# A first layer's bias moved from TensorE products to ScalarE's bias operand, and first layers two tiles ahead

**Profile.** How to read it: one execution, slowest core, us unless ns; L and a number is a source line. 1 busy time by engine, 2 the same in 40 slices (tenths; PEclk the granted TensorE clock), 3 DMA queues, 4 the chain that set the end, 5 groups by cost and what they waited for, 6 DMA issues and landing times. The chain is left out here.

```text
span 1534.2 us, 38788 instructions
## 1 busy us (share of the span) xinstructions
PE 1242.6 (81%) x13015; PEld 877.2 (57%) x13083; DVE 1118.5 (73%) x2562; ACT 918.3 (60%) x2561; POOL 882.9 (58%) x996
## 2 busy tenths in 40 slices
PE   5899999999999689989887389992549989886590
PEld 2566666666666455555554279982525556554580
DVE  6998989989896377787876546653858787885474
ACT  3887878888788366666664234432536666664343
POOL 3867766767676545567778635553543334454264
PEclk9999999999999899999998689995979999998795
DMA  4444434343220232222210122245132222110434
GB/s 166 155 153 152 156 140 162 145 149 110 74 82 28 71 74 59 51 60 72 56 48 29 43 63 79 73 99 116 42 97 64 58 53 58 50 35 11 118 97 113
DMA packets 157476, 132.74 MB, mean 87 GB/s; under 512 B 61846, under 2 KB 115397, under 8 KB 157283
## 3 DMA queue, kind: packets, MB, share of 16 engines
q1 hardware_dynamic: 149284, 116.22, 25.0%
q0 software_dynamic: 6656, 11.94, 2.4%
q10 hardware_dynamic: 1344, 2.10, 0.6%
HBM read 45.54 MB, written 44.45 MB: 59 GB/s over the span
## 5 line engine op out<-in xcount | busy, mean ns | idle before, releaser
L870 DVE TENSOR_REDUCE cross_negmax<-cross_scores 128x4 f32<-128x512 f32 x256 | 174.8, 686 | 63.6 <-PE cross_scores L510 62.1
L1460 POOL TENSOR_TENSOR own_pn<-own_p,own_recip 128x512 f32<-128x512 f32 x128 | 133.4, 1042 | 122.5 <-DVE own_recip L1514 120.0
L1468 POOL TENSOR_TENSOR own_qk_sum<-own_straight,own_swapped 128x512 f32<-128x512 f32 x128 | 172.2, 1345 | 38.3 <-DMA own_swapped<-own_crossed 33.5
L636 ACT ACTIVATE cross_pt<-cross_scoresT 128x512 f32<-128x512 f32 x256 | 152.3, 596 | 58.1 <-PE cross_scoresT L523 57.6
L1408 ACT ACTIVATE own_p<-own_scores,own_negmax 128x128 f32<-128x128 f32 x512 | 182.4, 376 | 6.3 <-DVE own_negmax L1520 6.3
L762 POOL TENSOR_TENSOR cross_less<-cross_addmask,cross_negmax 128x512 bf16<-128x512 bf16 x128 | 134.7, 1066 | 73.8 <-DVE cross_negmax L870 51.2
L522 PE MATMUL cross_scoresT<-cross_identb,cross_less 128*128 128x128 bf16 x1024 | 144.1, 221 | 16.5 <-POOL cross_less L762 12.9
L765 POOL CAST cross_less<-cross_negmax 128x512 bf16<-128x512 f32 x128 | 77.9, 618 | 122.4 <-DVE cross_negmax L870 111.5
L523 PE MATMUL cross_scoresT<-cross_q,cross_kblock 128*128 128x128 f16 x1024 | 144.0, 221 | 0.0
L630 ACT ACTIVATE cross_high<-cross_proj,cross_low_bias,cross_low_rows 128x512 f16<-128x512 f32 x120 | 93.1, 776 | 81.6 <-PE cross_proj L415 81.0
L522 PEld LDWEIGHTS cross_scoresT<-cross_identb,cross_less 128*128 128x128 bf16 x1024 | 101.7, 100 | 42.0 <-POOL cross_less L762 19.5
(11 more groups left out here) (367 smaller groups left out, 4129.7 us busy)
## 6 DMA issues: line engine op xcount, KB each, us to landing
own_swapped<-own_crossed SPq DMA_DIRECT2D x256, 128.0 KB, 2.0
slots<-own_unused SPq DMA_DIRECT2D x76, 260.0 KB, 2.3
cross_kblock<-cross_krows SPq DMA_DIRECT2D x256, 32.0 KB, 1.9
cross_wstage<-in_mix_w SPq DMA_DIRECT2D x32, 256.0 KB, 3.1
mix0x_xg<-slots SPq DMA_DIRECT2D x40, 130.0 KB, 2.4
cross_cin<-in_ctx SPq DMA_DIRECT2D x16, 256.0 KB, 2.9
cross_xin<-after SPq DMA_DIRECT2D x16, 256.0 KB
mix1x_stage<-in_mix_w SPq DMA_DIRECT2D x16, 256.0 KB, 3.5
```

The lines of the kernel that those rows point to most:

```text
L636: nc.scalar.activation(pt[u % 3][:], stp[u % 2][:], ACT.Exp, scale=scale).then_inc(s_exp, 1)
L870: nc.vector.tensor_reduce(negmax[u % NB][:], scp[u % 2][:].rearrange("p (h t) -> p h t", h=HU), AX.X, ALU.max, negate=True).then_inc(s_max, 1)
L1460: nc.gpsimd.tensor_tensor(pn[i][:], p[i][:], recip[i][:].unsqueeze(2).to_broadcast([P, HU, P]), ALU.mult)\
L1468: nc.gpsimd.tensor_tensor(qk_sum[f % NQS][:], straight[i][:], swapped[i][:], ALU.add).then_inc(s_qk, 1)
```

**Timings so far.**

| what | value |
|---|---|
| time, median of 3 runs | 1533.35 us (1533.05 to 1537.95) |
| the profiled execution: its time, and its span | 1536.03 us, 1534.2 us |
| mean granted TensorE clock over the span | 0.934 |
| TensorE, VectorE, ScalarE, GpSimd busy | 81%, 73%, 60%, 58% of the span |
| first mixture's expert stage | about 888 to 1035 us |
| bias products there (L1747) | 160 |
| ScalarE relu of 128x512 to fp16 there (L1810) | 80, mean 594 ns |
| ScalarE plain copy of 128x256, fp32 from PSUM to SBUF (L1432) | mean 406 ns |
| end of the first cross stage | last row scatters issued by GpSimd until 878.1; the constants' low row stored at 877.37 |

**Task.**

```python
def expert_fn(w):
    W1_e, b1_e, W2_e, b2_e = w
    return jax.nn.relu(xn @ W1_e + b1_e) @ W2_e + b2_e
full = jax.lax.map(expert_fn, (W1, b1, W2, b2))       # E = 8, hidden width 512
...
c = jnp.einsum('ef,efh->eh', jax.nn.relu(b1), W2) + b2
c_total = c.sum(axis=0)
...
output = jnp.sum(scores[..., None] * (sel_full - c_sel + c_total), axis=2)
```

**Modification.** For the planned mixture (the first) the bias product is gone. VectorE makes, behind the tile table, a table `b1t` of the bias columns of each tile, and ScalarE adds a column as the bias of its relu, four times 256 wide, into a new fp32 buffer `h` in SBUF. ScalarE then casts `h` to `hh`, and VectorE subtracts `hh` from `h`. A PSUM set is free again when ScalarE has read it. TensorE runs `up` two tiles ahead of `down`. The bias rows, their fill and their store are gone from the first cross stage. For the second mixture, only the steps between relu and low part are handed on per half tile instead of per tile.

```diff
@@ shared_mixture
-    m.b1p, m.c2p = sb("b1p", [P, E * F], F16), sb("c2p", [P, E * D], F16)
+    m.c2p = sb("c2p", [P, E * D], F16)
+    if m.planned:
+        m.b1t = sb("b1t", [P, tiles, F // P])
+    else:
+        m.b1p = sb("b1p", [P, E * F], F16)
...
@@ tile_table
                 nc.vector.tensor_scalar(mix.tile_expert[:], tile_of[:], float(E - 1), None, ALU.min)
+                nc.vector.tensor_scalar(tile_e[:], tile_of[:], float(E - 1), -16.0, ALU.min, ALU.add)
...
                 nc.vector.tensor_tensor(mix.tile_row[:], tile_of[:], tile_at[:], ALU.add).then_inc(s_table, 1)
+                link(nc.vector.tensor_tensor(past[:], tile_e[:].unsqueeze(2).to_broadcast([P, NT, E]),
+                                             iotam[:].to_broadcast([P, NT, E]), ALU.is_equal))
+                link(nc.vector.tensor_tensor(by_tile[:], past[:].unsqueeze(2).to_broadcast([P, NT, NF, E]),
+                                             b1c[:].rearrange("p (e c) -> p c e", c=NF).unsqueeze(1).to_broadcast([P, NT, NF, E]),
+                                             ALU.mult))
+                link(nc.vector.tensor_reduce(mix.b1t[:], by_tile[:], AX.X, ALU.add))
...
@@ expert_pass
+    LEAD = 2 if planned else 1
...
+        if planned:
+            h = many("h", 2, [P, NF * W])
...
             def up(j, e):
...
-                wait(pe, s_hl, j - 1)
+                wait(pe, s_h if planned else s_hl, NH * (j - 1))
...
-                    nc.tensor.matmul(o, mix.b1p[:, bass.ds(e * F + c * P, P)], ones_w[:], start=True, stop=False)
-                    nc.tensor.matmul(o, w1l[:, v], xh[i][:], start=False, stop=False)
+                    if not planned:
+                        nc.tensor.matmul(o, mix.b1p[:, bass.ds(e * F + c * P, P)], ones_w[:], start=True, stop=False)
+                    nc.tensor.matmul(o, w1l[:, v], xh[i][:], start=planned, stop=False)
...
             up(0, e[0])
+            if LEAD == 2:
+                turn(2)
+                up(1, e[1])
             for j in range(NT):
-                if j + 2 < NT:
-                    turn(j + 2)
-                if j + 1 < NT:
-                    up(j + 1, e[j + 1])
+                if j + LEAD + 1 < NT:
+                    turn(j + LEAD + 1)
+                if j + LEAD < NT:
+                    up(j + LEAD, e[j + LEAD])
                 down(j, e[j])
...
@@ expert_pass, scalar
             def hidden(j):
                 i = j % 2
                 act.wait_ge(s_H, j + 1)
+                if not planned:
+                    wait(act, s_Y, j - 1)
+                    for t in range(NH):
+                        nc.scalar.activation(hh[i][:, t * 512:(t + 1) * 512], pH[i][t][:], ACT.Relu).then_inc(s_hh, 1)
+                    return
+                wait(act, s_hl, NH * (j - 1))
+                for t in range(NH):
+                    for c in range(t * 512 // W, (t + 1) * 512 // W):
+                        ins = nc.scalar.activation(h[i][:, c * W:c * W + W], pH[i][t][:, c * W - t * 512:c * W - t * 512 + W],
+                                                   ACT.Relu, bias=mix.b1t[:, j, c:c + 1])
+                    ins.then_inc(s_h, 1)
                 wait(act, s_Y, j - 1)
                 for t in range(NH):
-                    ins = nc.scalar.activation(hh[i][:, t * 512:(t + 1) * 512], pH[i][t][:], ACT.Relu)
-                ins.then_inc(s_hh, 1)
+                    act.wait_ge(s_h, NH * j + t + 1)
+                    nc.scalar.copy(hh[i][:, t * 512:(t + 1) * 512], h[i][:, t * 512:(t + 1) * 512]).then_inc(s_hh, 1)
...
@@ expert_pass, vector
             def hidden(j):
                 i = j % 2
-                dve.wait_ge(s_hh, j + 1)
                 for t in range(NH):
                     c = slice(t * 512, (t + 1) * 512)
...
+                    dve.wait_ge(s_hh, NH * j + t + 1)
+                    if planned:
+                        ins = nc.vector.tensor_tensor(hl[i][:, c], h[i][:, c], hh[i][:, c], ALU.subtract)
...
             for j in range(NT):
-                if j + 2 < NT:
-                    tile(j + 2)
-                if j + 1 < NT:
+                if j + LEAD + 1 < NT:
+                    tile(j + LEAD + 1)
+                if LEAD == 1 and j + 1 < NT:
                     hidden(j + 1)
...
                 result(j)
+                if LEAD == 2 and j + 2 < NT:
+                    hidden(j + 2)
```

More of the change, by code:

```diff
@@ L68 @@
     b1p: object = None
+    b1t: object = None
     c2p: object = None
@@ L185, in cross_attention_pass @@
         wstage = many("wstage", NST, [P, F])
-        b1, b1h, b1l = sb("b1", [P, E * F // P]), sb("b1h", [P, E * F // P], F16), sb("b1l", [P, E * F // P], F16)
+        if not planned:
+            b1, b1h, b1l = sb("b1", [P, E * F // P]), sb("b1h", [P, E * F // P], F16), sb("b1l", [P, E * F // P], F16)
         b2r, c2l = sb("b2r", [1, E, D]), sb("c2l", [1, E * D], F16)
@@ L202, in cross_attention_pass @@
             need, end, jump = sb("need", [P, E]), sb("end", [P, E]), sb("jump", [P, E])
-            tile_of = sb("tile_of", [P, NT])
+            tile_of, tile_e = sb("tile_of", [P, NT]), sb("tile_e", [P, NT])
+            by_tile = sb("by_tile", [P, NT, NF, E])
         def ps(name):
@@ L309, in cross_attention_pass @@
             rfirst += [(gamma[:, 0, :], mw["gamma"].partition_broadcast(P)), (beta[:, 0, :], mw["beta"].partition_broadcast(P))]
-        rlate = [(b1[:], mw["b1"]), (b2r[:].rearrange("p e d -> p (e d)"), mw["b2"])]
-        if normed:
-            rlate += [(b1c[:], mw["b1c"])]
+        rlate = [(b1c[:], mw["b1c"]) if planned else (b1[:], mw["b1"]), (b2r[:].rearrange("p e d -> p (e d)"), mw["b2"])]
         if planned:
@@ L387, in _ @@
                     load_piece(pieces_at[t - 2] + NST)
-                if t == 12:
+                if t == 12 and not planned:
                     sp.wait_ge(s_fill, 2)
@@ L402, in _ @@
             sp.dma_start(mix.c2p[32:33, :], c2l[:]).then_inc(s_c2p, 16)
-            sp.wait_ge(s_b1p, 32)
+            if not planned:
+                sp.wait_ge(s_b1p, 32)
             sp.wait_ge(s_c2p, 16)
@@ L564, in constant_products @@
                 pe.wait_ge(s_el, PIECES)
-                pe.wait_ge(s_b1l, 2)
+                pe.wait_ge(s_b1l, 1)
                 pe.wait_ge(s_exp, NU)
@@ L724, in _ @@
                     act.wait_ge(s_rlate, NRL)
-                    nc.scalar.copy(b1h[:], b1[:]).then_inc(s_b1h, 1)
-                    if normed:
+                    if planned:
                         nc.scalar.activation(b1ch[:], b1c[:], ACT.Relu).then_inc(s_b1h, 1)
                     else:
-                        act.wait_ge(s_fill, 2)
+                        nc.scalar.copy(b1h[:], b1[:]).then_inc(s_b1h, 1)
+                        act.wait_ge(s_fill, 1)
                         nc.scalar.copy(mix.c2p[0:1, :], crow[:].rearrange("p e d -> p (e d)")).then_inc(s_c2h, 1)
@@ L751, in _ @@
             nc.gpsimd.memset(mix.c2p[:].bitcast(F32), 0.0).then_inc(s_fill, 1)
-            nc.gpsimd.memset(mix.b1p[:].bitcast(F32), 0.0).then_inc(s_fill, 1)
+            if not planned:
+                nc.gpsimd.memset(mix.b1p[:].bitcast(F32), 0.0).then_inc(s_fill, 1)
             def less_max(u):
@@ L999, in b1_low @@
             def b1_low():
-                dve.wait_ge(s_b1h, 2 if normed else 1)
-                nc.vector.tensor_tensor(b1l[:], b1[:], b1h[:], ALU.subtract).then_inc(s_b1l, 1)
-                if normed:
+                dve.wait_ge(s_b1h, 1)
+                if not planned:
+                    nc.vector.tensor_tensor(b1l[:], b1[:], b1h[:], ALU.subtract).then_inc(s_b1l, 1)
+                else:
                     nc.vector.scalar_tensor_tensor(out=b1cl[:], in0=b1c[:], scalar=0.0, in1=b1ch[:], op0=ALU.max,
@@ L1645, in expert_pass @@
         s_in, s_turn, s_xh, s_xl = [sem(f"slots_in{i}") for i in range(NX)], sem("slots_turned"), sem("x_high"), sem("x_low")
-        s_H, s_hh, s_hl, s_Y, s_y = sem("hidden_ps"), sem("hidden_high"), sem("hidden_low"), sem("out_ps"), sem("out_sb")
+        s_H, s_h, s_hh, s_hl, s_Y, s_y = sem("hidden_ps"), sem("hidden"), sem("hidden_high"), sem("hidden_low"), sem("out_ps"), sem("out_sb")
         s_o = [sem(f"results_out{i}") for i in range(NY)]
@@ L1754, in down @@
                 i = j % 2
-                pe.wait_ge(s_hl, j + 1)
+                pe.wait_ge(s_hl, NH * (j + 1))
                 wait(pe, s_y, j - 1)
@@ L1777, in expert_of @@
                     skip_runtime_bounds_check_because="the table is bounded where it is made")[1][0]
-            e = [expert_of(0), expert_of(1)]
+            e = [expert_of(j) for j in range(LEAD + 1)]
             pe.wait_ge(s_const, 16)
@@ L1783, in _ @@
             up(0, e[0])
+            if LEAD == 2:
+                turn(2)
+                up(1, e[1])
             for j in range(NT):
-                if j + 2 < NT:
-                    turn(j + 2)
-                if j + 1 < NT:
-                    up(j + 1, e[j + 1])
+                if j + LEAD + 1 < NT:
```

(29 more changed lines are left out.)

**Predicted.** The prediction took TensorE to bound the first mixture's expert stage, busy 25.00 of 25.00 us. Its terms, -17.4 + 3 + 2.2 - 0.5 = -12.7 us, gave a forecast of 1520.5 us, range 1514 to 1530.

**Effect.** The changed kernel takes 1520.35 us (median of 4, 1515.3 to 1525.06) beside 1534.84 us of the kernel before (median of 4): a ratio of 0.99, with 0.9881 to 0.992 as its 95% interval. In a later series, that of the experiments, it took 1519.07 us (4 runs) beside 1535.95 us (19 runs), a ratio of 0.9893 (0.9876 to 0.991). The profiled execution took 1525.06 us, with a span of 1523.2 us.

The account below looks back on a forecast made before the run.

Parts of the forecast that it names:

- The bias products: Expert stage, TensorE: four products a tile removed, 0.11 us each, 0.43 us a tile, 17.4 us in all.
- 3.05 us a tile on TensorE: Expert stage: the time of one tile of 256 slots without the bias products, down from 3.48 us.
- The stall that was feared on ScalarE: Expert stage: ScalarE needs 3.1 to 3.2 us a tile, a second limit taken at 3.13, giving back 3 us.
- one biased activation: ScalarE, expert stage: 0.52 us for 256 wide, about 0.10 overlapped, so four a tile at 0.42, 1.7 us.
- the two casts: ScalarE, expert stage: two casts of 512 from SBUF in each tile, 2 x 0.53 us.
- the cast of x: ScalarE, expert stage: one cast of x in each tile, 0.28 us.
- the handovers between them: ScalarE, expert stage: waits between its activations and casts, 0.1 to 0.2 us a tile.
- The table: Ahead of the expert stage: a comparison, a product and a sum, about 3.5 us, charged at 2.2 us.
- The constants' store: Store at 877.37, delayed by the added work; may slip only until the last row scatter, issued until 878.1, has landed.
- The deeper lead: End of the expert stage, where the last tile waits for its split: saves about 0.5 us.

**Why the prediction was right, and which terms were off.**

**The main cause is the one named.** The bias products were TensorE's time, and TensorE sets the pace of the expert stage. The prediction had 4 x 0.11 = 0.43 us a tile and 17.4 us in all. With nothing but these products put back into the changed kernel, as products with zeros, it took 1536.5 us instead of 1519.1, as much as the kernel before (ratio 1.0003, 0.999 to 1.0016). A tile takes 2.99 us without them and 3.42 with them.

The prediction expected 3.05 us a tile on TensorE, 3.48 less 0.43. The 3.48 was read from one pair of starts; with the pair before it (from 955.97) it is 3.46 a tile. So about 0.04 us a tile came from the rest of the change; from which part of it isn't shown.

**The stall that was feared on ScalarE didn't come.** The prediction took 3.1 to 3.2 us a tile for ScalarE, made it a second limit at 3.13 us, and gave back 3 us. This is the term that was off most. The duration of one biased activation was foreseen at 0.52 us, and it measured 0.476 (four in 1.57 us, so one every 0.37 us and not 0.42); the two casts took 1.05 us in all and not 1.06; the cast of x took 0.37 and not 0.28; and the handovers between them, foreseen at 0.1 to 0.2, cost nothing that the rows show. ScalarE's work is 2.87 us a tile (955.60 to 958.47) and TensorE's 2.99. The Trainium skill, in "ScalarE: Activation LUTs", section "What ACT_TABLE_LOAD costs", has about 280 ns and 0.833 ns an element for an activation with a bias column, and an overlap of about 93 ns from one to the next: an estimate of 493 ns and one every 400 ns here. The trace is a little below both.

The margin is thin, 0.12 us a tile: ScalarE is busy for 24.06 of 25 us. One more cast of 0.37 us on ScalarE would have made it the limit. GpSimd, which the prediction didn't price, has less margin still. Before the change it waited for VectorE's results in nearly every tile (39 times), after it only once, before the first store. Its two stores of a tile take 0.97 and 1.40 us with 0.30 us ahead of each, 2.97 us beside TensorE's 2.99. By these rows a faster TensorE would have met two other limits at once; no run was made for it.

**The table cost less than was charged.** The added work was estimated at 3.5 us from 0.48 us for 320 elements. At that rate it is 0.48 + 2 x 1.92 = 4.3 us, and it took 4.5 (868.14 to 872.60; its product over 1280 elements alone 2.39). The constants' store moved back by 4.5 us against VectorE's last cast of slot numbers, but the expert stage began only 0.9 us later by the same measure, and not 2.2. Before the change SyncE, which issues that store, had waited 3.8 us for the others at the end of the cross stage, and after it only 0.8. So 3.6 of the 4.5 us didn't reach the expert stage, 3.0 of them by that shorter wait. The prediction had judged this slack by the time at which the last scatters were issued.

**The deeper lead saved nothing at the end, but the change needs it.** The prediction credited it with 0.5 us. From the last tile's activations to the last result the stage takes 6.1 us, where it took 5.0 before: three second layers now come behind the last first layer, where it was two. What the lead does is in the middle: a tile's hidden rows now pass through ScalarE, ScalarE again and VectorE, about 3.5 us (955.56 to 959.00), and with one tile of lead TensorE has at most the 2.99 us of one tile to do meanwhile. With the lead set back to one tile TensorE waited at the second layer in every other tile, and the kernel took 1538.3 us, 19.2 more than the changed kernel and as slow as the kernel before or slightly slower (ratio 1.0013, 1.0 to 1.0026). The prediction did not see that the whole gain hangs on the lead.

**The sum.** 17.4 - 3 - 2.2 + 0.5 = 12.7 us were forecast and 14.5 measured in the first series of runs, 16.9 in a later one. The expert stage itself gave 18. With the terms as measured the sum is 17.4 - 0 - 0.9 - 1.1 = 15.4 us, and with the 0.04 us a tile of the rest 17.0; at the first sum of the position stage, right behind, the trace shows 17.4. So the mechanism was right and the charges against it too high. That the number of the first series came so near is in part luck: something was lost there outside the change, at least in the profiled execution, the slowest of the four. At the start of the second cross stage VectorE could not finish two tiny operations until GpSimd had done seven fills in a row, 9.35 us instead of the usual 3.55, and 6 us were lost there. In another execution with the short stall the span was 18.1 us under that of before. How often the long one comes was not measured: in five traces of ten cross stages with this order of fills it was there once. With GpSimd made to wait before its second large fill until the two operations were done, they took 0.36 us and the kernel 1516.2 us, 2.9 less than without that wait.

**What to carry to other kernels.**

Where one engine is busy without a gap, price its instructions by the distance of their starts and take away whole instructions; the trace then gives back just that sum, provided that the engine which takes over the work still fits under the new period. Work out that engine's time for one tile, and that of every other engine which the shorter period brings near its own limit, and, apart from it, the latency of the longer chain: the first decides whether the pace holds, the second how many tiles the work must run ahead. A part of a change that brings nothing by itself can be what the gain hangs on; a run with that part alone undone shows it.

**What the runs showed of the hardware.**

- GpSimd's fills of SBUF hold up small VectorE operations, and not for one fill only. The two fp32 operations `tensor_scalar` from SBUF to SBUF took 3.5 to 3.8 us as a pair where they began beside or just ahead of a fill of 3.5 us, 9.35 us where seven fills followed one another, and 0.36 us where GpSimd waited for them. A VectorE copy of 128x128 fp32 took 1.41 us, to the end of the fill beside it, and 0.22 where GpSimd was idle. A VectorE subtraction of two SBUF operands ran at its 0.69 us beside a fill. The Trainium skill, in "SBUF — State Buffer", section "Who interferes with whom", says that VectorE in a 2-port mode and GpSimd exclude one another for a whole instruction, and that a VectorE operation with two SBUF inputs doesn't contend with a GpSimd instruction that only writes. The trace agrees with the second by the 0.69 us. It fits the first, by the 3.5 us of one fill, if those VectorE operations ran in such a mode, which no row shows; and the 9.35 us go beyond it: the wait can last over several GpSimd instructions.
- GpSimd's indirect stores became longer: one of every two took 1.41 us and the other 0.97, where all took 0.97 before. GpSimd's timeline of the changed kernel:

```profile
957.17 0.97 POOL L1891 DMA_INDIRECT results<-mix0x_yo,mix0x_xg  x1 [0.30 <-issue]
958.45 1.40 POOL L1891 DMA_INDIRECT results<-mix0x_yo,mix0x_xg  x1 [0.30 <-issue]
960.15 0.97 POOL L1891 DMA_INDIRECT results<-mix0x_yo,mix0x_xg  x1 [0.30 <-issue]
```

  and VectorE's in the same stretch:

```profile
957.71 1.29 DVE L1915 TENSOR_TENSOR mix0x_hl<-mix0x_h,mix0x_hh 128x512 f16<-128x512 f32 x2
```

  The long one is the one issued while VectorE subtracts two SBUF operands (957.71 to 959.00). Before the change the subtraction took one operand from PSUM, and a store issued in the middle of it (1023.33, with the subtraction from 1022.91 to 1024.20) took 0.97 us. With the long one GpSimd's tile is 2.98 us (957.17 to 960.15), as long as TensorE's. That the subtraction makes the store longer is read from the traces; no run was made for it. At the stage's end the last scatter now starts 3.5 us after the last result and not 2.5, but not for this reason: the results of the last two tiles now come 1.45 us apart (1013.55 and 1015.00) and not 2.40, and GpSimd needs 2.55 us for the two stores of a tile. Where they came 2.70 us apart, in the run in which GpSimd waits at its fills, it was 2.4 us, with the long stores all the same.
